# A down-projection with tokens on the partitions, its gates as rows, and another order of the last batch

## The edit

- The down-projection takes the kept hidden values as weights (128 tokens at a time) and the down weights as the moving 256 columns, so that its sums have tokens on the partitions. A unit is 12 products of 256 columns in place of 6 of 512. `turn_y` and its transposes are gone.
- The gate now lies along the columns, the same for all partitions. Attention's SyncE writes it to DRAM as rows behind the transposes of head 3, and the feed-forward phase reads it back once, to all partitions.
- VectorE multiplies the sums by the gate (`scale_y`), GpSimd adds the residual (`add_y`); ScalarE has no part in it any more.
- In the last batch, the down units (1, 0) and (1, 1) of the batch before come behind the last gate and up products.
- The last batch's down-projection sums in `turn_ps`; the low parts of its last two units are made on VectorE, half of its residual sum on GpSimd and half on VectorE, and each half is stored by itself.

```diff
...
                 turn_probs(g)
+                if g == BEHIND + 1:
+                    sp.wait_ge(mods_steps, 10)
+                    for k in range(KT):
+                        sp.dma_start(gate_rows_out[:, k * P:(k + 1) * P].rearrange("b p -> p b"), mods[:, 2 * GB + k, 0:B], allow_slow_non_contiguous=True)\
+                          .then_inc(shared["gates_stored"], 16)
             store_attention(LAST, out_T_last)
...
         kept = [[sb(f"kept{c}_{s}", [P, GROUP, S], F32R) for s in ("hi", "lo")] for c in range(CT)]
-        y_T = sb("y_T", [P, KT, S], F32)
+        y_part = sb("y_part", [P, TT, D], F32)
         y_out = sb("y_out", [P, TT, D], F32)
...
         mod_ln = sb("mod_ln2", [P, 4], F32)
-        gate_now = sb("gate_now2", [P, KT], F32)
         bn = sb("bn2", [P, TT, 6], F32)
...
         shift = sb("shift2", [P, TT], F32)
+        gate_rows = sb("gate_rows_sb", [P, B, D], F32)
...
+        y_part_last, y_out_last = [t[:, :, :].rearrange("p a n -> p (a n)").rearrange("p (t d) -> p t d", d=D)
+                                   for t in (attn_in, x2)]
...
         def part(n, s):
...
         def turn_no(b):
...
-            return b * 2 * KT if isinstance(b, int) and b < 2 else 2 * 2 * KT + (b - 2) * 3 * KT
+            return b * 2 * KT
...
+            def store_last():
+                dst = out[LAST].rearrange("(t p) d -> p t d", p=P)
+                for k in range(KT):
+                    sp.wait_ge(y_last_ready[k], 1)
+                    sp.dma_start(dst[:, 2 * k:2 * k + 2, :], y_out_last[:, 2 * k:2 * k + 2, :]).then_inc(stored, 16)
...
             load(1, after=False)
...
             sp.wait_ge(out_T_free, 16 * (B + 1))
+            sp.wait_ge(shared["gates_stored"], 16 * KT)
+            sp.dma_start(gate_rows[:, :, :].rearrange("p b d -> p (b d)"),
+                         gate_rows_in.rearrange("b d -> (b d)").partition_broadcast(P)).then_inc(gates_loaded, 16)
             for b in range(3, B):
...
                 store(b - 3)
-            for b in range(B - 3, B):
+            for b in range(B - 3, LAST):
                 store(b)
-            sp.wait_ge(stored, 16 * B)
+            store_last()
+            sp.wait_ge(stored, 16 * (B + 1))
...
+            def add_y(b):
+                if b > 0:
+                    pool.wait_ge(stored, 16 * b)
+                for k in range(KT):
+                    rows = slice(2 * k, 2 * k + 2)
+                    rest = x1_first[:, rows, :] if b == 0 else x1[:, b - 1, rows, :]
+                    pool.wait_ge(y_scaled, KT * b + k + 1)
+                    pool.tensor_tensor(y_out[:, rows, :], y_part[:, rows, :], rest, ALU.add).then_inc(y_ready, 1)
...
             def batch(b, first=False, last=False):
+                if b >= 2:
+                    add_y(b - 2)
                 if not first:
...
             batch(B - 1, last=True)
-            kept_lo(B - 1, 1)
+            kept_lo(B - 1, 1, range(2))
+            add_y(B - 2)
+            pool.wait_ge(y_last_scaled, 1)
+            pool.tensor_tensor(y_out_last[:, 0:2, :], y_part_last[:, 0:2, :], x1[:, LAST - 1, 0:2, :], ALU.add)\
+                .then_inc(y_last_ready[0], 1)
...
-            def scale_y(b, after=True):
...
-                if after:
-                    act.wait_ge(y_scaled, KT * b)
-                act.copy(gate_now[:, :], mods[:, 2 * GB:2 * GB + 2, bass.ds(b, 1)].rearrange("p m o -> p (m o)"))\
-                   .then_inc(gate_picked, 1)
-                act.wait_ge(gate_picked, b + 1)
-                act.wait_ge(down_summed, b + 1)
-                for k in range(KT):
-                    act.activation(y_T[:, k, :], down_ps[k][:, :], ACT.Copy, scale=gate_now[:, k:k + 1])\
-                       .then_inc(y_scaled, 1)
...
-            def batch(b, first=False, last=False, y_after=True):
+            def batch(b, first=False, last=False):
                 for j in range(GROUP):
...
                     kept_his(b, 0)
-                if not first:
-                    scale_y(b - 1, y_after)
                 if not last:
...
             act.wait_ge(out_T_free, 16 * (B + 1))
-            batch(1, y_after=False)
-            for b in range(2, B - 1):
+            for b in range(1, B - 1):
                 batch(b)
             batch(B - 1, last=True)
+            act.wait_ge(down_summed, KT * LAST)
             kept_his(B - 1, 1)
-            scale_y(B - 1)
...
-            def final(b, turn, stores=True):
-                if stores:
-                    dve.wait_ge(stored, 16 * b)
+            def scale_y(b):
+                if b == 0:
+                    dve.wait_ge(gates_loaded, 16)
                 for k in range(KT):
-                    dve.wait_ge(turned, turn + k + 1)
-                    dve.tensor_tensor(y_out[:, 2 * k:2 * k + 2, :], turn_ps[k][:, :].rearrange("p (t d) -> p t d", t=2),
-                                      x1_of(b, slice(2 * k, 2 * k + 2)), ALU.add).then_inc(y_ready, 1)
...
-            def batch(b, first=False, last=False, y=True, stores=True):
+                    dve.wait_ge(down_summed, KT * b + k + 1)
+                    if b > 0:
+                        dve.wait_ge(y_ready, KT * b - KT + k + 1)
+                    dve.tensor_tensor(y_part[:, 2 * k:2 * k + 2, :], down_ps[k][:, :].rearrange("p (t d) -> p t d", t=2),
+                                      gate_rows[:, b:b + 1, :].to_broadcast([P, 2, D]), ALU.mult).then_inc(y_scaled, 1)
...
+            def last_kept_lo():
+                for j in (2, 3):
+                    dve.wait_ge(kept_hi, unit_no(LAST, 1, j) + 1)
+                    dve.tensor_tensor(kept[1][1][:, j, :], hid[1][:, j, :], kept[1][0][:, j, :].bitcast(F32),
+                                      ALU.subtract).then_inc(kept_last_ready, 1)
...
+            def last_output():
+                for k in range(KT):
+                    dve.wait_ge(down_summed, KT * LAST + k + 1)
+                    dve.tensor_tensor(y_part_last[:, 2 * k:2 * k + 2, :], turn_ps[k][:, :].rearrange("p (t d) -> p t d", t=2),
+                                      gate_rows[:, LAST:B, :].to_broadcast([P, 2, D]), ALU.mult).then_inc(y_last_scaled, 1)
+                dve.wait_ge(y_last_scaled, KT)
+                dve.tensor_tensor(y_out_last[:, 2:4, :], y_part_last[:, 2:4, :], x1[:, LAST - 1, 2:4, :], ALU.add)\
+                   .then_inc(y_last_ready[1], 1)
...
+            def batch(b, first=False, last=False):
                 turn = turn_no(b)
+                if b >= 2:
+                    scale_y(b - 2)
                 for j in range(GROUP):
...
                         rank_part(b - 1, 1, j)
-                    if j == 0 and y:
-                        final(b - 2, turn, stores)
                     if j == 2 and not last:
-                        residual(b + 1, turn + (KT if y else 0))
+                        residual(b + 1, turn)
                 if first:
...
-            batch(0, first=True, y=False)
-            batch(1, y=False)
-            batch(2, stores=False)
-            for b in range(3, B - 1):
+            batch(0, first=True)
+            for b in range(1, B - 1):
                 batch(b)
...
                 rank_part(B - 1, 1, j)
-            turn = turn_no(B - 1) + KT
-            final(B - 2, turn)
-            final(B - 1, turn + KT)
+            last_kept_lo()
+            scale_y(B - 2)
+            last_output()
...
             def turn_attn(b):
...
                 turn_back(attn_in)
...
-            def turn_y(b):
-                pe.wait_ge(y_scaled, KT * b + KT)
-                turn_back(y_T)
...
             def turn_h(b):
...
             def down(b, c, j, free=True):
-                if c == 0 and j == 0 and free:
+                sums = turn_ps if b == LAST else down_ps
+                if c == 0 and j == 0 and free and b < LAST:
                     pe.wait_ge(y_scaled, KT * b)
-                pe.wait_ge(kept_ready, unit_no(b, c, j) + 1)
-                for k in range(KT):
-                    cols = slice(k * P, (k + 1) * P)
-                    t = c * GROUP + j
-                    for n, (l, r) in enumerate(split_passes(wd[0][:, t, cols], wd[1][:, t, cols],
-                                                            kept[c][0][:, j, :], kept[c][1][:, j, :])):
-                        mm = pe.matmul(down_ps[k][:, :], l, r, start=(t == 0 and n == 0),
-                                       stop=(t == UNITS - 1 and n == 2))
-                if t == UNITS - 1:
-                    mm.then_inc(down_summed, 1)
...
-            def batch(b, first=False, last=False, y=True, down_free=True):
+                if b == LAST and c == 1 and j >= 2:
+                    pe.wait_ge(kept_last_ready, j - 1)
+                else:
+                    pe.wait_ge(kept_ready, unit_no(b, c, j) + 1)
+                t = c * GROUP + j
+                for tile in range(TT):
+                    rows = slice(tile * P, (tile + 1) * P)
```

(49 more changed lines are left out.)

## The program it belongs to

```python
sa, ca, ga, sb, cb, gb = six (8, 1, 256) parts of silu(c) @ wmod
gb = (2 * (gb >= 0) - 1) * maximum(abs(gb), 0.25)          # ga alike
h = layernorm(x) * (1 + ca) + sa                           # x: (8, 512, 256)
x = x + ga * attention(h)                                  # 16 heads of 128
h = layernorm(x) * (1 + cb) + sb
hid = silu(h @ w_gate) * (h @ w_up)                        # (8, 512, 1024)
hid = of each 4 neighbours keep the 2 largest by magnitude, the others 0
out = x + gb * (hid @ w_down)                              # w_down: (1024, 256)
```

## The kernel as it stood

| what | us |
|---|---|
| median of 3 runs (range) | 1595.51 (1595.3 to 1596.71) |
| profiled execution, its time | 1596.08 |
| profiled execution, its span | 1594.2 |
| PE busy | 1533.7 (96%) |
| PEld busy | 1338.9 (84%) |
| DVE busy | 1314.4 (82%) |
| ACT busy | 1133.3 (71%) |
| POOL busy | 970.7 (61%) |

### Its profile

The page is one execution under the profiler, slowest core; times in us unless marked ns, Lnnn a source line. Parts: engine busy times, 40 slices in busy tenths (PEclk is TensorE's granted clock), DMA queues, the critical chain, the costliest instruction groups (busy, mean ns, idle before and its releaser), DMA issues. The chain is left out here.

```text
span 1594.2 us, 25650 instructions
## 1 busy us (share of the span) xinstructions
PE 1533.7 (96%) x8368; PEld 1338.9 (84%) x8368; DVE 1314.4 (82%) x2808; ACT 1133.3 (71%) x2515; POOL 970.7 (61%) x1220
## 2 busy tenths in 40 slices
PE   5799999999999999999999999999999889999997
PEld 4688888888888888888888888888888667888885
DVE  5788888888888888888888888888888748788876
ACT  4677777778777877877777778777777645555552
POOL 2467766776676667667766666677666734454454
PEclk9899999999999999999999999999999979999998
DMA  6454555545554645565455655455654620111100
GB/s 224 107 92 92 87 117 95 95 86 113 95 97 83 120 86 90 92 124 89 87 113 95 95 91 113 86 87 88 135 94 91 139 93 27 40 40 54 40 14 26
DMA packets 455461, 144.81 MB, mean 91 GB/s; under 512 B 435360, under 2 KB 447648, under 8 KB 455328
## 3 DMA queue, kind: packets, MB, share of 16 engines
q1 hardware_dynamic: 455328, 143.18, 46.3%
HBM read 25.70 MB, written 8.39 MB: 21 GB/s over the span
## 5 line engine op out<-in xcount | busy, mean ns | idle before, releaser
L382 POOL TENSOR_SCALAR probs<-probs,row_inv 128x512 f32<-128x512 f32 (+3 forms) x512 | 265.6, 540 | 407.3 <-DVE row_inv L636 389.0
L388 POOL TENSOR_TENSOR half_lo<-probs,half_hi 128x512 f16<-128x512 f32 (+3 forms) x512 | 499.2, 1006 | 17.8 <-DMA turned_lo<-half_lo 12.9
L480 ACT ACTIVATE probs<-probs,neg_max 128x512 f32<-128x512 f32 (+3 forms) x512 | 285.4, 558 | 267.2 <-DVE neg_max L631 266.5
L631 DVE CUSTOM_DVE_ANT_0 probs<-probs,key_rel 128x512 f32<-128x512 f32 (+3 forms) x512 | 268.6, 543 | 56.3 <-DVE probs L625 1.5
L625 DVE TENSOR_SCALAR probs<-ring 128x512 f32<-128x512 f32 (+1 forms) x384 | 227.5, 593 | 3.8 <-POOL half_lo L388 2.1
L448 ACT CAST half_hi<-probs 128x512 f16<-128x512 f32 (+3 forms) x512 | 208.2, 459 | 5.1 <-POOL probs L382 3.1
L454 ACT ACTIVATE pT_hi<-turned_hi 128x1664 fp32r<-128x1664 f16 x128 | 204.2, 1595 | 2.1 <-DMA turned_hi<-half_hi 2.1
L968 POOL TENSOR_TENSOR kept_lo<-hid,kept_hi 128x512 fp32r<-128x512 f32 x64 | 106.8, 1696 | 149.9 <-ACT kept_hi L1032 149.9
L612 DVE TENSOR_SCALAR pT_lo<-turned_lo 128x1664 fp32r<-128x1664 f16 x128 | 178.8, 1397 | 4.5 <-DMA turned_lo<-half_lo 4.3
L705 PE MATMUL ring<-kT_hi,qT_hi 128*128 128x512 f32 (+3 forms) x512 | 167.3, 327 | 14.0 <-DVE kT_lo L598 13.8
L774 PE MATMUL ring<-pT_lo,v_hi 128*128 128x512 f32 (+3 forms) x512 | 166.5, 325 | 0.0
(11 more groups left out here) (174 smaller groups left out, 4082.4 us busy)
## 6 DMA issues: line engine op xcount, KB each, us to landing
xin<-x SPq DMA_DIRECT2D x9, 512.0 KB, 4.8
out<-y_out SPq DMA_DIRECT2D x8, 512.0 KB, 2.9
attn_T<-out_T SPq DMA_DIRECT2D x7, 512.0 KB, 4.0
x<-x SPq DMA_DIRECT2D x7, 512.0 KB, 4.1
attn_in<-attn_T SPq DMA_DIRECT2D x7, 512.0 KB, 5.1
turned_hi<-half_hi SPq DMA_TRANSPOSE x128, 3.9
turned_lo<-half_lo SPq DMA_TRANSPOSE x128, 4.3
stage_pT<-wqT SPq DMA_DIRECT2D x2, 512.0 KB, 4.7
```

The costliest lines, as they stand in the source:

```text
L382: pool.tensor_scalar(blk, blk, row_inv[:, n:n + 1], PROB_SCALE, ALU.mult, ALU.mult).then_inc(probs_ready, 1)
L388: pool.tensor_tensor(half[1][:, cols], probs[:, AREA[i]:AREA[i] + WIDTH[i]], half[0][:, cols], ALU.subtract).then_inc(half_lo_ready, 1)
L480: act.activation(blk, blk, ACT.Exp, bias=neg_max[:, i:i + 1], scale=-1.0, accum_out=row_sum[:, n:n + 1]).then_inc(exp_done, 1)
L631: dve.tensor_tensor_reduce(blk, blk, key_rel[:, S - WIDTH[i]:S], -SLOPE[h], 3e38, ALU.add, ALU.min, neg_max[:, i:i + 1]).then_inc(max_read ...
```

## A guess before measuring

It took TensorE alone to bound the second phase between batches; batches -0.8 us, tail -4.0 us and the gates' way through DRAM +0.3 us summed to -4.5 us, giving 1591.0 us, range 1588.0 to 1595.5.

## On the chip

Run time stayed within half a per cent, up by 0.24%.

The changed kernel takes 1598.88 us (median of 11 runs, 1595.36 to 1599.7) beside 1594.75 us for the kernel before on the same chip: a ratio of 1.0024, 95% interval 1.0014 to 1.0033. It is slower by 0.24%, where 1591.0 us had been forecast.

What follows compares the result with a forecast made beforehand.

Steps and rivals of the forecast that it cites:

- room beside a TensorE that never waits: Feed-forward batches: VectorE's two y passes, ScalarE two fewer, GpSimd two more sums of 1.66 us a batch all fit beside TensorE.
- milder way to a miss: Feed-forward phase and tail: GpSimd's sums slow VectorE and the tail gives nothing, 1595 us; slower in all 0.18.
- The products: Down units on TensorE: twelve 256-column products take 1.44 us where six of 512 took 1.36 us.
- the forecast of -0.8 us over all batches: Batches before the tail: 56 units gain 4.5 us, six batches lose 5.3 us of transposes, net -0.8 us.
- The store of the gates: Gates through DRAM: 2048 four-byte pieces, 3.3 us on all engines, mostly beside other work, cost +0.3 us.
- The order of the last batch: Tail: last gate/up products no longer behind two down units (2.7 us); 2.1 us arrive at the tail's first hid.
- The shorter end: Behind the last half unit: only a product and a sum remain before the end, 1.9 us less.

## Afterwards

### Why the prediction was wrong

**The main cause.** The change gave GpSimd two residual sums per batch, and they ran beside VectorE's comparisons, which took 4.02 us in place of 1.82 us. TensorE then waited up to 0.9 us in every batch for rows that come from VectorE, and the time from one batch of the feed-forward phase to the next went from 35.55 to 36.3 us. Without the sums (the residual left out) the changed kernel had a batch of 35.17 us and took 1593.15 us in place of 1598.88 us; with the same sums some 20 us later in the batch it had 35.17 us too and took 1593.72 us; two sums put into the kernel before, with nothing else of the change, made its batch 36.46 us and its time 1598.75 us.

The step that failed was the claim that the moved work "all" has "room beside a TensorE that never waits". It was read from the chain of waits, where TensorE stood alone between batches, and no row looked at how early the other engines' results were there. In the kernel before, the normalized rows were ready at 1526.53 us and TensorE took them at 1526.67 us; the changed kernel, in which TensorE waits for these rows, has the same 0.14 us between ready and taken. So there was no room on that path, although VectorE stood idle for 2.24 us at another place of the batch. The prediction's milder way to a miss had named GpSimd's sums, but had put the time at 1595 us, 3.9 us too low.

**The products: right.** A down unit of twelve 256-column products was forecast at 1.44 us and took 1.43 us. Where TensorE sets the batch it is 35.17 us, 0.38 us under the old one; the forecast of -0.8 us over all batches was of the right sign. This gain was there and was covered by the waits.

**The store of the gates: mis-sized.** Forecast at 0.3 us, it cost 2.0 us in the trace at head 4, and with the store alone in the kernel before 3.0 us there and 0.17% of the time (interval 0.05 to 0.29%). The estimate spread the pieces over all DMA engines at 26 ns each and hid them "mostly beside other work". The transposes of the next head wait on the same queue, and the trace gives 11.1 us from issue to landing for 4 KB of these pieces, where a transpose takes 3.9 us (median of 128).

**The order of the last batch: right, then given back.** The last hidden product (VectorE's product of gate and up values) came 2.2 us earlier after the first of its half, forecast at 2.1 us. But TensorE then had nothing left and stood idle for 4.6 us ahead of the last units, which began at half clock.

**The shorter end: lost to the same idle time.** It was forecast at -1.9 us; from the last hidden product to the end the changed kernel took 29.84 us, the old one 29.54 us. The forecast carried the old rate of the last products over. With 36 products that nobody reads put into the gap, the last ones took 5.57 us in place of 7.82 us, and this stretch took 27.66 us, 1.9 us less than in the old kernel. That the sum agrees so well is in part luck: behind the last product 5.4 us were left in place of 6.8 us, some 1.4 us less, with and without the added products; the other 0.5 us came ahead of that, where nothing had been forecast.

By the forecast's terms: -0.8 became +3.5 us, +0.3 became +2.0 us, -2.1 became -2.2 us, -1.9 became +0.3 us; together 3.6 us between the spans of the two traces, in place of -4.5 us.

With the sums later in the batch (but not in the last one), the store moved to the start of the feed-forward phase and the added products at the end, the changed kernel took 1589.0 us, 0.9967 of the kernel before (0.9955 to 0.9980). Not all of this is the new projection's: the kernel before, with only the new order of the last batch and added products, took 0.9984 (0.9972 to 0.9996).

What stays open: how much of the 0.9967 the projection alone is worth, since no run has it without the new order and the added products and with its prices removed. Executions of the kernel before on one chip lie between 1591.0 and 1599.4 us, and no run tells what sets that spread; single traces are therefore compared by steps and distances, not by their ends.

### What to carry to other kernels

Room for moved work is read at the wait where two paths meet, not from the chain of waits or from an engine's busy share: look how long the slower input had been ready when it was taken, and compare that with the same gap where the wait is known to bind. In this kernel, work moved to GpSimd was paid by VectorE too while both ran, and the place decided the price: beside a wait of VectorE the same sums lengthened no batch. When work ahead of the last products gets shorter, look at TensorE's clock there: a longer idle time can cost as much as was won. Products that nobody reads gave that back here, where they filled the gap: in one run they ended too early and the clock fell again (0.72), in another they ended late and seem to have cost 0.5 us.

### What the runs showed of the hardware

GpSimd's operations lengthened VectorE's, and only some of them. Two comparisons took 1.82 us alone and 4.02 us beside two sums, a count of wins (a bf16 sum of comparison results) 0.69 us and 1.78 us beside a sum, a copy of two columns 0.16 us and 0.66 us beside low parts. The product that reads one input from PSUM was not touched: in the kernel before with two sums added, one took 0.68 us beside a sum, and in the changed kernel the mean is as before while that of the comparisons is not (lines of VectorE, 1340 to 1560 us: busy, mean ns):

```profile
L1148 DVE TENSOR_TENSOR hid<-up_ps,silu 128x512 f32<-128x512 f32 x49 | 33.5, 684 | 24.4 <-ACT silu L1053 15.6 <-POOL kept_lo L987 8.7
L1155 DVE TENSOR_TENSOR beats<-mag 128x512 bf16<-128x512 f32 x12 | 14.7, 1225 | 0.0
```

Before, these were 686 and 680 ns. The Trainium skill (SBUF — State Buffer, Who interferes with whom) says that a VectorE operation with two SBUF inputs contends with a GpSimd operation that reads SBUF, while one with at most one SBUF input does not outside the two-port modes. The trace agrees for the comparisons and the product, 1225 ns against 684 ns; whether the copy, which has one SBUF input and was lengthened too, ran in a two-port mode, no run here shows.

TensorE's granted clock was 1.00 in the stretch before a 4.6 us idle time and 0.50 behind it, and 1.00 throughout when products filled that time. The Trainium skill (TensorE: Matmul & The Clock Gate, HAM oscillation — how this bites in real kernels) tells of a wait that sends the array back to the lower clock; the runs with added products agree, by 2.2 us at the end of this kernel.
